# Weight preparation in blocks of 2048 columns in place of 1024, with three staging buffers in place of six

## The chip, the cores and the metric

The kernel runs on all 8 cores of one Trainium2 chip. Each core takes one of the four sequences and every second 128-token tile of it, and computes a whole transformer layer for those tokens; the cores don't exchange data. The metric is the device time of the slowest core in microseconds (us).

## The reference

A layer is an attention block and a feed-forward block, each behind a layer norm and with a residual. Batch 4, 4096 tokens, width 2048, 16 query heads and 4 key/value heads of 128, hidden width 8192.

```python
def ternary_matmul(x, w):
    return jnp.matmul(x, jnp.sign(w).T)
...
xq = activation_quant(rms_norm(x))
g = jax.nn.silu(ternary_matmul(xq, W_g))
u = ternary_matmul(xq, W_u)
p = g * u
return ternary_matmul(p, W_d)
...
x = x + _L0_attn_ref(_layernorm(x, axis=-1), L0_attn_Wq, ...)
x = x + _L0_ffn_ref(_layernorm(x, axis=-1), L0_ffn_W_g, L0_ffn_W_u, L0_ffn_W_d)
```

The three feed-forward weights are used only by their signs and transposed. Turning them into that form is the work that the change touches.

## The kernel before

The program is a list of operations in program order. `Prog.op` (line 71) derives each one's dependencies from the tile keys that it reads and writes, and every engine runs its own operations strictly in that order, with semaphore waits in front. T is TensorE (PE), S is ScalarE (ACT), V is VectorE (DVE), G is GpSimd (POOL) and Y is SyncE (SP). A DMA is issued by the engine that is named, in its place in that engine's order. Eight semaphores go round per queue, so a DMA on POOL also waits for the one issued eight before it (line 81).

*Phase 1* (lines 359 to 398) runs over 32 token tiles t: load x, layer norm, transpose (`transpose16`, line 277), 32 matmuls for K and V (line 379), bias and transposes for K, and the store of V. At the end of each step from t = 1 on stands `drain_prep(per1)` with per1 = 4.

*Phase 2* (lines 437 to 543) runs over the core's own 16 token tiles j: query projection from `Wq_sb`, causal attention over the four groups g, residual, and the store of x1 by a DMA on ACT's queue (line 539). At the end of each j stands `drain_prep(per2)` with per2 = 24 as long as items are left.

*Phase 3* (from line 545, behind a barrier) is the feed-forward block. It reads the prepared weights from the HBM tensors `swg_scr`, `swu_scr` and `swd_scr`.

*The preparation.* `prep_srcs` lists items of 128 rows by 1024 columns: 256 for W_g and W_u in turn, then 128 for W_d, 384 in all. `prep_issue` (line 299) loads an item by a DMA on POOL's queue that casts f32 to bf16 into one of six `wst` buffers. `prep_compute` (line 306) has three operations: eight transposes on PE into the one PSUM bank `wtr` (line 310), one Sign activation on ACT from `wtr` to the one SBUF buffer `wtg` (line 315), and a DMA on POOL's queue from `wtg` to HBM (line 318). `drain_prep` (line 339) issues loads until five items are issued beyond those done, then computes one item.

There is one `wtr` and one `wtg`. So the transposes of an item wait until the Sign of the item before has read `wtr`, and a Sign waits until the store of the item before has read `wtg`. Below, T is the eight transposes and S the Sign activation. Since 124 of the items fall in phase 1 (4 in each of 31 steps), 260 are left for phase 2, which is ten drains of 24 (j = 0 to 9) and one of 20 (j = 10). After a drain PE goes on to the transposes of the next token tile, so all of the drain that stands before PE's last T delays the rest.

Of the kernel before, what the change touches and what calls it, by code (L numbers as in the profile page):

```python
# [7 lines left out]
BF16 = mybir.dt.bfloat16  # L8
I32 = mybir.dt.int32
AX = mybir.AxisListType.X  # L10
AF = mybir.ActivationFunctionType
# [156 lines left out]
def build_program(cfg: Cfg):  # L168
# [3 lines left out]
    E, FH = cfg.E, cfg.FH  # L172
# [9 lines left out]
    d_wg = nc.dram_tensor("w_g", [FH, E], F32, kind="ExternalInput").ap()  # L182
    d_wu = nc.dram_tensor("w_u", [FH, E], F32, kind="ExternalInput").ap()
# [9 lines left out]
    d_sg = nc.dram_tensor("swg_scr", [HT, 128, E], BF16).ap()  # L193
    d_su = nc.dram_tensor("swu_scr", [HT, 128, E], BF16).ap()
# [3 lines left out]
    p = Prog(nc)  # L198
    SB = nc.alloc_sbuf_tensor
    PS = nc.alloc_psum_tensor  # L200

    identb = SB("sb_identb", [128, 128], BF16)
# [18 lines left out]
    wtr = PS("wtr", [128, 1024], BF16)  # L221
    K_kvA, K_kvB = KEY_B[0:2], KEY_B[2:4]
    K_xtr1, K_ktr1, K_wtr = KEY_B[4:6], [KEY_B[6]], [KEY_B[7]]
# [2 lines left out]
    xln_tm = [SB(f"xln_tm{i}", [128, E], BF16) for i in range(2)]  # L226
    xln_fm = [SB(f"xln_fm{i}", [128, E], BF16) for i in range(2)]
    Kd = [SB(f"Kd{g}", [128, NT * 128], BF16) for g in range(G)]
    NWST = 6
    wst = [SB(f"wst{i}", [128, 1024], BF16) for i in range(NWST)]  # L230
    wtg = SB("wtg0", [128, 1024], BF16)
    sb_savedB = (nc.sbuf_base, nc.sbuf_top)
    Wkv_sb = SB("Wkv_sb", [128, EC, 2 * G * 128], BF16)
    ktm = SB("ktm", [128, G * 128], BF16)
# [50 lines left out]
    for sb_t, key, src in ((identb, "identb", d_identb),  # L285
# [4 lines left out]
             writes=[(key,)], dma_q="dY")  # L290
    p.op("S", lambda s: s.mul(bqs[:], bqs[:], RSQ),
         reads=[("bqs",)], writes=[("bqs",)])
    for ech in range(EC):
        p.op("G", lambda g, c=ech: g.dma_start(out=Wkv_sb[:, c, :], in_=d_wkv[c]),
             writes=[("wkv", ech)], dma_q="dG")

    prep_srcs = []

    def prep_issue(k):
        src_ap, scr_ap, ncol, scr_key = prep_srcs[k]  # L300
        wb = k % len(wst)
        p.op("G", lambda g, wb=wb, ncol=ncol, src_ap=src_ap: g.dma_start(
                out=wst[wb][:, 0:ncol], in_=src_ap),
             writes=[("wst", wb)], dma_q="dG")

    def prep_compute(k):
        src_ap, scr_ap, ncol, scr_key = prep_srcs[k]
        wb = k % len(wst)
        nb = ncol // 128
        p.op("T", lambda t, nb=nb, wb=wb: [t.transpose(  # L310
                wtr[:, 128 * c:128 * c + 128],
                wst[wb][:, 128 * c:128 * c + 128],
                identb[:]) for c in range(nb)],
             reads=[("wst", wb), ("identb",)], writes=K_wtr)
        p.op("S", lambda s, nb=nb: s.activation(  # L315
                wtg[:, 0:128 * nb], wtr[:, 0:128 * nb], AF.Sign),
             reads=K_wtr, writes=[("wtg",)])
        p.op("G", lambda g, ncol=ncol, scr_ap=scr_ap: g.dma_start(
                out=scr_ap, in_=wtg[:, 0:ncol]),
             reads=[("wtg",)], writes=[scr_key], dma_q="dG")  # L320

    PW = min(1024, E)
    for ht in range(HT):
        for hf in range(E // PW):
            prep_srcs.append((d_wg[128 * ht:128 * ht + 128, PW * hf:PW * hf + PW],
                              d_sg[ht][:, PW * hf:PW * hf + PW], PW, ("dsg", ht)))
            prep_srcs.append((d_wu[128 * ht:128 * ht + 128, PW * hf:PW * hf + PW],
                              d_su[ht][:, PW * hf:PW * hf + PW], PW, ("dsu", ht)))
    PWD = min(PW, FH)
    for dt in range(DT):  # L330
        for hcg in range(FH // PWD):
# [4 lines left out]
    n_prep = len(prep_srcs)  # L336
    state = {"issued": 0, "done": 0}

    def drain_prep(k):
        while k > 0 and state["done"] < n_prep:  # L340
            while state["issued"] < min(n_prep, state["done"] + 5):
                prep_issue(state["issued"])
                state["issued"] += 1
            prep_compute(state["done"])
            state["done"] += 1
            k -= 1
# [13 lines left out]
    for t in range(NT):  # L360
# [8 lines left out]
        def kv_mms(te, kv=kv, b=b):  # L369
            out = []  # L370
            for c in range(EC):
# [8 lines left out]
             writes=K_kv)  # L380
        p.op("S", lambda s, kv=kv: s.activation(ktm[:], kv[:, 0:512], AF.Copy),
             reads=K_kv, writes=[("ktm",)])
# [3 lines left out]
             reads=[("ktm",), ("identb",)], writes=K_ktr1)  # L386
# [4 lines left out]
             reads=K_ktr1 + [("bkT",)], writes=[("Kd", t)])  # L391
        p.op("V", lambda v, kv=kv, b=b: v.tensor_tensor(vtl[b][:], kv[:, 512:1024],
                                                   bvb[:], ALU.add),
             reads=K_kv + [("bvb",)], writes=[("vtl", b)])
        p.op("S", lambda g, t=t, b=b: g.dma_start(out=d_vs[t], in_=vtl[b][:]),
             reads=[("vtl", b)], writes=[("dvs", t)], dma_q="dA")
        if t >= 1:
            drain_prep(per1)
# [25 lines left out]
    for ech in range(EC):  # L424
        extra = [("ktm",), ("vtl", 0), ("vtl", 1), ("bvb",)] if ech == 0 else []
        p.op("G", lambda g, c=ech: g.dma_start(out=Wq_sb[:, c, :], in_=d_wq[c]),
             writes=[("wq", ech), ("wkv", ech)] + extra, dma_q="dG")
# [10 lines left out]
    for j in range(NO):  # L438
# [5 lines left out]
        def q_mms(te, b=b):  # L444
            out = []
            for c in range(EC):
# [9 lines left out]
             writes=sum(K_qps, []))  # L456
# [4 lines left out]
             reads=sum(K_qps, []) + [("bqs",)], writes=[("Qg",)])  # L461
# [3 lines left out]
        for g in range(G):  # L465
# [6 lines left out]
                 reads=[("dvs", kt) for kt in range(nkt)],  # L472
                 writes=[("vsb", vb)], dma_q="dY")
# [24 lines left out]
            for pp in range(npair):  # L498
                k0 = 2 * pp
                s2b = pp % 2  # L500
                for half in range(2):
# [5 lines left out]
                         reads=[("Kd", k0 + half), ("Qg",)],  # L507
                         writes=[K_s2[s2b][half]])
# [3 lines left out]
                     reads=K_s2[s2b] + [("c127",)],  # L512
                     writes=[("et", k0), ("et", k0 + 1)])
                if pp == npair - 1:
                    for half in range(2):
# [5 lines left out]
                             reads=[("et", kt), ("msk", b)], writes=[("et", kt)])  # L521
                if pp >= 1:
# [7 lines left out]
                 reads=K_den, writes=[("rden", g)])  # L530
# [6 lines left out]
                 reads=K_ops[ob] + [("rden", g), ("xst", b)],  # L537
                 writes=[("x1sb", g)])
        p.op("S", lambda g, j=j: g.dma_start(out=d_x1[j], in_=x1sb[:]),
             reads=[("x1sb", gg) for gg in range(G)],  # L540
             writes=[("dx1", j)], dma_q="dA")
        drain_prep(per2)
    drain_prep(n_prep)

    p.barrier()
# [28 lines left out]
         writes=[("identf",)], dma_q="dY")  # L574
# [3 lines left out]
    for grp in range(NG):  # L578
        for jj in range(GT):
# [4 lines left out]
                 reads=[("dx1", j4)], writes=[("xst", b)], dma_q="dY")  # L584
            for r in range(4):
# [4 lines left out]
                     reads=[("xst", b), ("identf",)], writes=K_x1tr)  # L590
# [3 lines left out]
                     reads=K_x1tr, writes=[("x1f", jj, r)])  # L594
# [4 lines left out]
                 reads=[("t1",)], writes=[("am",)])  # L599
            p.op("V", lambda v: v.reciprocal(st2[:, 7:8], st2[:, 4:5]),  # L600
                 reads=[("am",)], writes=[("ram",)])
            p.op("V", lambda v: v.tensor_scalar(st2[:, 5:6], st2[:, 7:8],
                                                127.0, None, ALU.mult),
                 reads=[("ram",)], writes=[("s",)])
# [3 lines left out]
                 reads=[("am",)], writes=[("rs",)])  # L608
            for c in range(4):
# [4 lines left out]
                     reads=[("t1",), ("s",)], writes=[("t1",)])  # L614
                p.op("V", lambda v, sl=sl: v.tensor_scalar(
                        i32[:], t1[:, sl], MAGIC, None, ALU.subtract),
                     reads=[("t1",)], writes=[("i32",)])
                p.op("V", lambda v, sl=sl: v.tensor_scalar(
                        xq_tm[:, sl], i32[:], st2[:, 6:7], None, ALU.mult),
                     reads=[("i32",), ("rs",)], writes=[("xq_tm",)])  # L620
# [3 lines left out]
                 reads=[("xq_tm",), ("identb",)], writes=K_xqtr)  # L624
# [3 lines left out]
                 reads=K_xqtr, writes=[("xqf", jj)])  # L628
# [3 lines left out]
        for ht in range(HT):  # L632
# [3 lines left out]
                 reads=[("dsg", ht)], writes=[("swg", hb)], dma_q="dA")  # L636
            p.op("S", lambda s, ht=ht, hb=hb: s.dma_start(
                    out=swu_t[hb][:], in_=d_su[ht]),
                 reads=[("dsu", ht)], writes=[("swu", hb)], dma_q="dA")

            def gu(te, wt, pp):
# [5 lines left out]
                 reads=[("swg", hb)] + xq_keys, writes=K_gps[hb])  # L647
            p.op("T", lambda te, hb=hb: gu(te, swu_t[hb], u_ps[hb]),
                 reads=[("swu", hb)] + xq_keys, writes=K_ups[hb])
            p.op("S", lambda s, hb=hb: s.activation(  # L650
                    g_sb[:, 0:NTOK], g_ps[hb][:, 0:NTOK], AF.Silu),
                 reads=K_gps[hb], writes=[("g_sb",)])
# [3 lines left out]
                 reads=K_ups[hb] + [("g_sb",)], writes=[("pg", ht)])  # L656

        pg_keys = [("pg", ht) for ht in range(HT)]
        for dt in range(DT):
# [3 lines left out]
                 reads=[("dsd", dt, h) for h in range(FH // min(1024, FH))],  # L663
                 writes=[("swd", db)], dma_q="dA")
# [4 lines left out]
                 reads=[("swd", db)] + pg_keys, writes=K_dps[db])  # L669
# [3 lines left out]
                 reads=K_dps[db] + x1_keys, writes=[("osb", db)])  # L673
            p.op("Y", lambda g, grp=grp, dt=dt, db=db: g.dma_start(
                    out=d_out[grp, dt], in_=out_sb[db][:]),
                 reads=[("osb", db)], dma_q="dY")
# [76 lines left out]
```

How the kernel before makes its waits and increments, by code:

```python
            def emit_engine(ename, engobj):  # L137
                water = dict.fromkeys(sems, 0)
                for rec in by_eng[ename]:
                    for pr in rec.deps:
                        s, v = pr.sem_val
                        if water[s] < v:
                            engobj.wait_ge(sems[s], v)
                            water[s] = v
                    th = throttle.get(rec.idx)
                    if th is not None and water[th[0]] < th[1]:
                        engobj.wait_ge(sems[th[0]], th[1])
                        water[th[0]] = th[1]
                    insts = rec.emit(engobj)
                    if rec.sem_val is not None:
                        s, v = rec.sem_val
                        last = insts[-1] if isinstance(insts, (list, tuple)) else insts
                        last.then_inc(sems[s], 16 if rec.dma_q else 1)
                for q, owner in (("dY", "Y"), ("dA", "S"), ("dG", "G")):
                    if owner == ename:
                        for i in range(self.NPOOL):
                            if totals[(q, i)] > 0 and water[(q, i)] < totals[(q, i)]:
                                engobj.wait_ge(sems[(q, i)], totals[(q, i)])
```

## Time and profile before

| what | us |
|---|---|
| median of 4 runs (lowest to highest) | 6995.18 (6845.68 to 7225.98) |
| the profiled execution | 6835.93 |
| its span, slowest core (all cores 6799.7 to 6834.4) | 6834.4 |
| PE busy / DVE / ACT / POOL | 4444.5 / 922.7 / 1400.2 / 442.3 |

The profiled execution's time is its span and 1.5 us around it. Busy times are of one core, and overlap; the span is longer than any of them, so the waits between engines decide. The preparation ends at about 2803 us of the span; phase 1 goes up to about 820 us.

### The profile page before, as it was taken

How to read it: one execution, taken by the hardware profiler on the slowest of the kernel's cores; microseconds unless marked ns; L12 is line 12 of the kernel's file. 1: busy time of each engine (PE TensorE's matmuls, PEld its weight loads, DVE VectorE, ACT ScalarE, POOL GpSimd, SP SyncE). 2: the span in 40 equal slices, each digit the busy share in tenths (PEclk: the TensorE clock that was granted, in tenths of full speed). 3: DMA queues.
4: the chain of work that ended last, by engine and by line, in shares of the span. 5: the costliest groups of instructions: out<-in, count | busy, mean ns of one | idle time of the engine just before them, and what ended most of it. 6: DMA issues, size and time to landing. Idle time of an engine off the chain costs nothing.

```text
span 6834.4 us, 82931 instructions; the slowest of 8 cores (6799.7 to 6834.4 us)
## 1 busy us (share of the span) xinstructions
PE 4444.5 (65%) x31680; PEld 2430.2 (36%) x31680; DVE 922.7 (14%) x1744; ACT 1400.2 (20%) x1751; POOL 442.3 (6%) x820
## 2 busy tenths in 40 slices
PE   4555434344443445577568897588984889948899
PEld 2333223333333233455323343233432333423334
DVE  2222200000000000011220001300013000040000
ACT  1222122233332434465410000100001000010000
POOL 1111111111111100000000000000000000000000
PEclk8777656666666677799779998799996999969999
DMA  6666654444444433222123343233431334413344
GB/s 147 134 134 137 134 107 93 95 97 96 98 97 101 95 78 78 59 66 57 45 85 131 136 159 124 75 135 136 152 144 66 132 136 148 154 58 133 136 146 156
DMA packets 341870, 767.06 MB, mean 112 GB/s; under 512 B 166128, under 2 KB 170352, under 8 KB 323056
## 3 DMA queue, kind: packets, MB, share of 16 engines
q10 hardware_dynamic: 89856, 423.66, 17.5%
q0 software_dynamic: 91904, 218.16, 16.8%
q1 hardware_dynamic: 159728, 119.93, 6.3%
q8 instruction: 267, 4.37, 0.3%
q14 instruction: 115, 0.94, 0.0%
HBM read 736.48 MB, written 138.41 MB: 128 GB/s over the span
## 4 chain that ended last, share of the span: by engine, by line
PE 44%; DMA 29%; ACT 12%; issue 8%; DVE 6%; ACTq 1%; POOLq 0%; DVEq 0%; POOL 0%; SPq 0%
PE g_ps L642 14%; DMA swg<-swg_scr 13%; PE d_ps L665 7%; PE x1tr L665 6%; DMA swd_scr<-wtg 5%; ACT wtg L315 5%; ACT etb L509 4%; DMA swg_scr<-wtg 4%; PE o_ps L480 4%; PE q_ps L448 4%; DMA swu_scr<-wtg 4%; PE s L503 3%; PE kvB L373 2%; PE kvA L373 2%; DVE stats L258 1%
## 5 line engine op out<-in xcount | busy, mean ns | idle before, releaser
L310 PE MATMUL wtr<-sb_identb,wst 128*128 128x128 bf16 x3072 | 358.4, 290 | 1216.7 <-ACT wtg L315 1216.7
L642 PE MATMUL g_ps<-xqf,swg 128*128 128x512 bf16 x4096 | 931.8, 381 | 215.3 <-DMA swg<-swg_scr 208.7
L642 PE MATMUL u_ps<-xqf,swu 128*128 128x512 bf16 x4096 | 925.8, 379 | 0.0
L310 PEld LDWEIGHTS wtr<-sb_identb,wst 128*128 128x128 bf16 x3072 | 274.1, 130 | 1291.1 <-issue 1291.0
L315 ACT ACTIVATE wtg<-wtr 128x1024 bf16<-128x1024 bf16 x384 | 393.8, 1025 | 1297.9 <-DMA swd_scr<-wtg 473.4
L642 PEld LDWEIGHTS g_ps<-xqf,swg 128*128 128x128 bf16 x4096 | 383.7, 98 | 762.4 <-issue 342.5
L509 ACT ACTIVATE etb<-s,sb_c 128x1024 bf16<-128x1024 f32 x544 | 594.6, 1113 | 252.1 <-PE s L503 247.2
L480 PE MATMUL o_ps<-v_sb,etb 128*128 128x128 bf16 x4352 | 448.4, 221 | 216.6 <-ACT etb L509 138.2
L642 PEld LDWEIGHTS u_ps<-xqf,swu 128*128 128x128 bf16 x4096 | 400.7, 98 | 483.3
L480 PEld LDWEIGHTS o_ps<-v_sb,etb 128*128 128x128 bf16 x4352 | 384.5, 100 | 413.8 <-issue 408.8
L650 ACT ACTIVATE g_sb<-g_ps 128x512 bf16<-128x512 f32 x256 | 152.9, 597 | 1834.8 <-PE g_ps L642 1834.7
L665 PE MATMUL d_ps<-pgrp,swd 128*128 128x512 bf16 x2048 | 454.5, 383 | 22.0 <-DMA swd<-swd_scr 22.0
L665 PE MATMUL x1tr<-pgrp,swd 128*128 128x512 bf16 x2048 | 447.2, 379 | 0.0
L653 DVE TENSOR_TENSOR pgrp<-u_ps,g_sb 128x512 bf16<-128x512 f32 x256 | 177.1, 692 | 1852.2 <-PE u_ps L642 1852.2
L485 PE MATMUL den_ps<-sb_onesb,etb 128*128 128x1 bf16 x4352 | 418.4, 168 | 0.0
L503 PE MATMUL s<-Qg,Kd 128*128 128x512 bf16 x1088 | 342.8, 408 | 73.7 <-ACT Qg L457 69.1
L485 PEld LDWEIGHTS den_ps<-sb_onesb,etb 128*128 128x128 bf16 x4352 | 371.1, 97 | 14.2 <-issue 9.1
L665 PEld LDWEIGHTS d_ps<-pgrp,swd 128*128 128x128 bf16 x2048 | 201.9, 99 | 270.0 <-issue 33.7
L448 PE MATMUL q_ps<-xln_fm,Wq_sb 128*128 128x128 bf16 x4096 | 249.2, 227 | 73.3 <-DMA Wq_sb<-wq_in 48.1
L665 PEld LDWEIGHTS x1tr<-pgrp,swd 128*128 128x128 bf16 x2048 | 200.3, 98 | 241.8
L282 DVE COPY xln_fm<-xtr 128x2048 bf16<-128x2048 bf16 x48 | 58.7, 1224 | 1629.6 <-PE xtr L278 1629.6
L448 PEld LDWEIGHTS q_ps<-xln_fm,Wq_sb 128*128 128x128 bf16 x4096 | 246.7, 102 | 76.9 <-issue 76.9
(65 smaller groups left out, 2197.7 us busy)
## 6 DMA issues: line engine op xcount, KB each, us to landing
swg<-swg_scr ACTq DMA_DIRECT2D x256, 512.0 KB, 3.6
swu<-swu_scr ACTq DMA_DIRECT2D x256, 512.0 KB, 4.5
swd<-swd_scr ACTq DMA_DIRECT2D x64, 2048.0 KB, 8.2
xst<-x_full SPq DMA_DIRECT2D x32, 1024.0 KB, 6.2
wst<-w_g POOLq DMA_DIRECT2D x128, 256.0 KB, 4.7
wst<-w_u POOLq DMA_DIRECT2D x128, 256.0 KB, 4.7
swg_scr<-wtg POOLq DMA_DIRECT2D x128, 256.0 KB, 2.4
swu_scr<-wtg POOLq DMA_DIRECT2D x128, 256.0 KB, 2.5
```

The lines of the kernel that those rows point to most:

```text
L310: p.op("T", lambda t, nb=nb, wb=wb: [t.transpose(wtr[:, 128 * c:128 * c + 128], wst[wb][:, 128 * c:128 * c + 128], identb[:]) for c in ran ...
L315: p.op("S", lambda s, nb=nb: s.activation(wtg[:, 0:128 * nb], wtr[:, 0:128 * nb], AF.Sign), reads=K_wtr, writes=[("wtg",)])
L373: out.append(te.matmul(kv[:, 512 * half:512 * half + 512], xln_fm[b][:, 128 * c:128 * c + 128], Wkv_sb[:, c, 512 * half:512 * half + 512], ...
L448: out.append(te.matmul(q_ps[h // 4][:, 128 * (h % 4):128 * (h % 4) + 128], Wq_sb[:, c, 128 * h:128 * h + 128], xln_fm[b][:, 128 * c:128 * ...
L480: out.append(te.matmul(o_ps[ob][:, 128 * h:128 * h + 128], etb[:, 512 * kt + 128 * h:512 * kt + 128 * h + 128], v_sb[vb][:, 128 * kt:128 * ...
L485: out.append(te.matmul(den_ps[:, 4 * g + h:4 * g + h + 1], etb[:, 512 * kt + 128 * h:512 * kt + 128 * h + 128], onesb[:, 0:1], start=(st a ...
L503: half=half: te.matmul(s2[s2b][:, 512 * half:512 * half + 512], Kd[g][:, 128 * kt:128 * kt + 128], Qg[:, g, :], start=True, stop=True),
L509: p.op("S", lambda s, k0=k0, s2b=s2b: s.activation(etb[:, 512 * k0:512 * k0 + 1024], s2[s2b][:], AF.Exp, bias=c127[:, 3:4]), reads=K_s2[s2 ...
L642: return [te.matmul(pp[:, 0:NTOK], wt[:, 128 * c:128 * c + 128], xqf[:, NTOK * c:NTOK * c + NTOK], start=(c == 0), stop=(c == EC - 1)) for ...
L650: p.op("S", lambda s, hb=hb: s.activation(g_sb[:, 0:NTOK], g_ps[hb][:, 0:NTOK], AF.Silu), reads=K_gps[hb], writes=[("g_sb",)])
L653: p.op("V", lambda v, ht=ht, hb=hb: v.tensor_tensor(pgrp[:, NTOK * ht:NTOK * ht + NTOK], u_ps[hb][:, 0:NTOK], g_sb[:, 0:NTOK], ALU.mult), ...
L665: p.op("T", lambda te, dt=dt, db=db: [te.matmul(d_ps[db][:, 0:NTOK], swd_t[db][:, 128 * hc:128 * hc + 128], pgrp[:, NTOK * hc:NTOK * hc + ...
```

## The change

Items become 128 rows by 2048 columns, so there are 192. `wst` is three buffers of 2048 columns and `wtg` one of 2048. `prep_compute` runs over an item's two halves of 1024 columns: T and S for each half, through the same `wtr`, and then one store of the whole item. `drain_prep` issues loads until two items are issued beyond those done. per1 becomes 2 and per2 12, so the same columns fall in each drain: 62 items in phase 1, then ten drains of 12 and one of 10.

```diff
-    NWST = 6
-    wst = [SB(f"wst{i}", [128, 1024], BF16) for i in range(NWST)]
-    wtg = SB("wtg0", [128, 1024], BF16)
+    wst = [SB(f"wst{i}", [128, E], BF16) for i in range(3)]
+    wtg = SB("wtg0", [128, E], BF16)
...
+        for h0 in range(0, nb, 8):
+            hn = min(8, nb - h0)
+            p.op("T", lambda t, h0=h0, hn=hn, wb=wb: [t.transpose(
+                    wtr[:, 128 * c:128 * c + 128],
+                    wst[wb][:, 128 * (h0 + c):128 * (h0 + c) + 128],
+                    identb[:]) for c in range(hn)],
+                 reads=[("wst", wb), ("identb",)], writes=K_wtr)
+            p.op("S", lambda s, h0=h0, hn=hn: s.activation(
+                    wtg[:, 128 * h0:128 * (h0 + hn)], wtr[:, 0:128 * hn],
+                    AF.Sign),
+                 reads=K_wtr, writes=[("wtg",)])
...
-    PW = min(1024, E)
+    PW = E
...
-            while state["issued"] < min(n_prep, state["done"] + 5):
+            while state["issued"] < min(n_prep, state["done"] + 2):
```

PE and ACT keep the same instructions in the same order; their waits change. On ACT, in phase 1's step t = 2 of the kernel before, every S (L315) waits for a semaphore sem_dG of POOL's DMA queue, which is the store of the item before:

```order
L395 DMA v_scr<-vtl0 128x512 [waits sem_V]
L315 ACTIVATE wtg0<-wtr 128x1024 [waits sem_T,sem_S,sem_dG3]
L315 ACTIVATE wtg0<-wtr 128x1024 [waits sem_T,sem_S,sem_dG5]
L315 ACTIVATE wtg0<-wtr 128x1024 [waits sem_T,sem_S,sem_dG7]
L315 ACTIVATE wtg0<-wtr 128x1024 [waits sem_T,sem_S,sem_dG1]
L246 ACTIVATE st2<-st2,sb_c127 128x1 [waits sem_V]
```

The same place on ACT in the changed kernel (the line is now L316):

```order
L396 DMA v_scr<-vtl0 128x512 [waits sem_V]
L316 ACTIVATE wtg0<-wtr 128x1024 [waits sem_T,sem_S,sem_dG4]
L316 ACTIVATE wtg0<-wtr 128x1024 [waits sem_T,sem_S]
L316 ACTIVATE wtg0<-wtr 128x1024 [waits sem_T,sem_S,sem_dG6]
L316 ACTIVATE wtg0<-wtr 128x1024 [waits sem_T,sem_S]
L245 ACTIVATE st2<-st2,sb_c127 128x1 [waits sem_V]
```

Only an item's first S waits for a store; its second one waits for PE alone. On PE, the same step before, where each T reads another `wst` buffer:

```order
L310 MATMUL wtr<-sb_identb,wst4 128x128 [waits sem_dG4,sem_T]
L310 MATMUL wtr<-sb_identb,wst4 128x128 x7
L310 MATMUL wtr<-sb_identb,wst5 128x128 [waits sem_dG6,sem_T,sem_S]
L310 MATMUL wtr<-sb_identb,wst5 128x128 x7
L310 MATMUL wtr<-sb_identb,wst0 128x128 [waits sem_dG0,sem_T,sem_S]
L310 MATMUL wtr<-sb_identb,wst0 128x128 x7
L310 MATMUL wtr<-sb_identb,wst1 128x128 [waits sem_dG2,sem_T,sem_S]
L310 MATMUL wtr<-sb_identb,wst1 128x128 x7
L278 MATMUL xtr1<-sb_identb,xln_tm1 128x128 [waits sem_V]
```

The same place on PE in the changed kernel:

```order
L311 MATMUL wtr<-sb_identb,wst2 128x128 [waits sem_dG3,sem_T]
L311 MATMUL wtr<-sb_identb,wst2 128x128 x7
L311 MATMUL wtr<-sb_identb,wst2 128x128 [waits sem_T,sem_S]
L311 MATMUL wtr<-sb_identb,wst2 128x128 x7
L311 MATMUL wtr<-sb_identb,wst0 128x128 [waits sem_dG5,sem_T,sem_S]
L311 MATMUL wtr<-sb_identb,wst0 128x128 x7
L311 MATMUL wtr<-sb_identb,wst0 128x128 [waits sem_T,sem_S]
L311 MATMUL wtr<-sb_identb,wst0 128x128 x7
L277 MATMUL xtr1<-sb_identb,xln_tm1 128x128 [waits sem_V]
```

Each T still waits for the S before it (sem_S); two in turn now read one buffer, and only the first of them waits for a load. On POOL before, loads (L302) and stores (L318) of quarter-megabyte blocks alternate, and the first five loads stand ahead of the first store:

```order
L302 DMA wst0<-w_g 128x1024 [waits sem_dG0]
L302 DMA wst1<-w_u 128x1024 [waits sem_dG1]
L302 DMA wst2<-w_g 128x1024 [waits sem_dG2]
L302 DMA wst3<-w_u 128x1024 [waits sem_dG3]
L302 DMA wst4<-w_g 128x1024 [waits sem_dG4]
L318 DMA swg_scr<-wtg0 128x1024 [waits sem_S,sem_dG5]
L302 DMA wst5<-w_u 128x1024 [waits sem_dG6]
L318 DMA swu_scr<-wtg0 128x1024 [waits sem_S,sem_dG7]
```

The same place on POOL in the changed kernel (loads are L301, stores L320):

```order
L301 DMA wst0<-w_g 128x2048 [waits sem_dG0]
L301 DMA wst1<-w_u 128x2048 [waits sem_dG1]
L320 DMA swg_scr<-wtg0 128x2048 [waits sem_S,sem_dG2]
L301 DMA wst2<-w_g 128x2048 [waits sem_dG3]
L320 DMA swu_scr<-wtg0 128x2048 [waits sem_S,sem_dG4]
L301 DMA wst0<-w_u 128x2048 [waits sem_dG0,sem_T,sem_dG5]
```

Now two loads stand ahead of the first store, and the load of an item k + 1 stands right behind the store of item k - 1.

## Rows read from the trace of the kernel before

**Rows 1.** The page, part 4: the chain that ended last, by line.

```profile
PE g_ps L642 14%; DMA swg<-swg_scr 13%; PE d_ps L665 7%; PE x1tr L665 6%; DMA swd_scr<-wtg 5%; ACT wtg L315 5%; ACT etb L509 4%; DMA swg_scr<-wtg 4%; PE o_ps L480 4%; PE q_ps L448 4%; DMA swu_scr<-wtg 4%; PE s L503 3%; PE kvB L373 2%; PE kvA L373 2%; DVE stats L258 1%
```

**Rows 2.** The page, part 5 (columns: busy us, mean ns | idle before, releaser): Sign.

```profile
L315 ACT ACTIVATE wtg<-wtr 128x1024 bf16<-128x1024 bf16 x384 | 393.8, 1025 | 1297.9 <-DMA swd_scr<-wtg 473.4
```

**Rows 3.** Chain, 956 to 990 us, undisturbed drain (columns: start us, us, what).

```profile
969.12 1.03 ACT wtg L315
...
970.70 2.38 DMA swg_scr<-wtg
...
973.16 1.03 ACT wtg L315
```

**Rows 4.** Timeline of the same item, PE, then POOL (start us, us, what [idle before]).

```profile
970.29 1.01 PE L310 MATMUL wtr<-sb_identb,wst 128*128 128x128 bf16 x8 [3.16 <-ACT wtg L315]
...
970.70 0.54 POOL L318 DMA_DIRECT2D swg_scr<-wtg  x1 [2.96 <-ACT wtg L315]
971.25 0.53 POOL L302 DMA_DIRECT2D wst<-w_u  x1
```

**Rows 5.** Windows: PE busy (x), PEld, DVE, ACT, POOL, PEclk, DMA share, GB/s; the same drain.

```profile
956.75:989.57 32.82, 8.09 (x64) 6.19 (x64) 0.00 (x0) 8.20 (x9) 8.62 (x16) 0.50 0.61 125
```

**Rows 6.** Waits from 908 to 2810 us, phase 2's drains: us in total, times, longest.

```profile
ACT wtg L315 <- DMA swd_scr<-wtg: 473.4, 122, 11.3
...
ACT wtg L315 <- DMA swg_scr<-wtg: 256.3, 66, 10.8
...
ACT wtg L315 <- DMA swu_scr<-wtg: 209.0, 61, 6.0
```

**Rows 7.** Waits from 60 to 800 us, phase 1 (30 steps).

```profile
ACT wtg L315 <- DMA swg_scr<-wtg: 207.0, 60, 6.7
...
ACT wtg L315 <- DMA swu_scr<-wtg: 100.4, 30, 4.5
```

**Rows 8.** Chain of one step of phase 1, 333 to 362 us.

```profile
334.32 0.40 PE ktr L383 x4
...
334.80 0.13 ACT Kd L387
...
346.03 1.03 ACT wtg L315
...
347.20 1.01 PE wtr L310 x8
348.21 1.72 PE xtr L278 x16
```

**Rows 9.** The page, part 6: DMA issues, KB each, median us to landing.

```profile
wst<-w_g POOLq DMA_DIRECT2D x128, 256.0 KB, 4.7
...
swg_scr<-wtg POOLq DMA_DIRECT2D x128, 256.0 KB, 2.4
...
v_scr<-vtl ACTq DMA_DIRECT2D x32, 128.0 KB, 2.1
```

**Rows 10.** Landing times of line L539, the 1 MB stores of x1.

```profile
DMA to landing us min/median/max: 4.8/8.4/10.2
```

**Rows 11.** DMA queue 0 (POOL's), 956.75 to 989.57 us: packets, MB, share.

```profile
q0 software_dynamic: 1753, 4.12, 61.3%
```

**Rows 12.** DMA queue 0, 822 to 846 us, where only Wq_sb is loaded.

```profile
q0 software_dynamic: 1268, 4.65, 103.5%
```

**Rows 13.** Landing times of line L426, the 16 loads of Wq_sb.

```profile
DMA to landing us min/median/max: 5.7/21.9/24.2
```

**Rows 14.** Timeline of ACT, the first items of the drain behind j = 4.

```profile
1553.39 0.34 ACTq L539 DMA_DIRECT2D x_scr<-x1sb  x1
...
1564.56 1.02 ACT L315 ACTIVATE wtg<-wtr 128x1024 bf16<-128x1024 bf16 x1 [9.65 <-DMA swg_scr<-wtg]
1570.66 1.02 ACT L315 ACTIVATE wtg<-wtr 128x1024 bf16<-128x1024 bf16 x1 [5.07 <-DMA swu_scr<-wtg]
```

**Rows 15.** Landing times of line L302, all loads of wst.

```profile
DMA to landing us min/median/max: 4.0/4.7/18.2
```

More of the change, by code:

```diff
@@ L309, in prep_compute @@
         nb = ncol // 128
[L310 to L317, printed above, removed]
+        for h0 in range(0, nb, 8):
[9 more added lines that the diff above has]
+                 reads=K_wtr, writes=[("wtg",)])
         p.op("G", lambda g, ncol=ncol, scr_ap=scr_ap: g.dma_start(
@@ L320, in prep_compute @@
              reads=[("wtg",)], writes=[scr_key], dma_q="dG")
-    PW = min(1024, E)
+    PW = E
     for ht in range(HT):
[L324 to L328, printed above, removed]
+        prep_srcs.append((d_wg[128 * ht:128 * ht + 128, :], d_sg[ht], E,
+                          ("dsg", ht)))
+        prep_srcs.append((d_wu[128 * ht:128 * ht + 128, :], d_su[ht], E,
+                          ("dsu", ht)))
     PWD = min(PW, FH)
```

## The prediction

> **What bounds the kernel now.** I read the views in this order: the chain that ended last, for the share that the change can touch; the group of Sign, for what ACT waits on; the waits of phase 1 and phase 2 apart, since the two place the preparation differently; then the chain and the timeline of a few single items, for the parts of one cycle; last the DMA rows, for sizes that the kernel before doesn't use.
>
> The chain gives the stores `swd_scr`, `swg_scr` and `swu_scr` 5, 4 and 4%, and Sign 5% [rows 1]: together 18% of 6834.4, about 1230 us. Sign itself takes 1.025 us, 384 times; before it ACT is idle for 1297.9 us, mostly until a store has landed [rows 2]. One undisturbed item reads: Sign 1.03, then 0.55 until POOL issues the store, 2.38 until it has landed, and the next Sign starts 4.04 after the last one did [rows 3]. PE's eight transposes take 1.01 and run beside the store [rows 4], so they cost nothing now; the granted clock there is 0.50, which is 1.2 of 2.4 GHz [rows 5]. So the cycle is Sign plus store, and neither PE, POOL nor the loads end it: every wait of Sign in the drains that counts here is on a store.
>
> How many stores stand in the path? In phase 2 the last transposes of a drain wait for the Sign before them, and PE then goes on; so a drain of 24 exposes 23 stores, the last of 20 exposes 19: 10 x 23 + 19 = 249. The waits show just that many, 122 + 66 + 61, with 473.4 + 256.3 + 209.0 = 938.7 us, mean 3.77 [rows 6]. In phase 1 there are 60 + 30 waits in 30 steps, 307.4 us, mean 3.42 [rows 7], three per step; but PE leaves for the next token tile after the fourth T, which needs only the third Sign (Sign, 0.14, T for 1.01, then `xtr` at once [rows 8]), so the third wait lies beside the K and V matmuls. Two per step are exposed, 62 in 31 steps.
>
> **What the change removes.** Half of the stores. A drain of 12 large items exposes 11, the drain of 10 exposes 9: 10 x 11 + 9 = 119 in place of 249. In phase 1 it is one per step, 31 in place of 62. POOL issues 384 DMAs fewer, at about 0.54 each [rows 4], but POOL waits anyway, and its part is in the 0.55 and 2.38 already, so nothing more is counted.
>
> **What it adds, first: transposes in the path.** An item's second T waits for its first Sign (one `wtr`), and its second Sign for that T, with no store to run beside. The price is 0.14 from Sign to PE and 1.01 for T [rows 8], and 0.10 from PE to ACT: the four `ktr` transposes start at 334.32, are 0.38 to 0.40 long, and the ACT instruction behind them starts at 334.80 [rows 8]. That makes 1.25. At the end of a drain or step such a T was exposed before as well. So the new ones are 130 - 11 = 119 in phase 2, 149 us, and 62 - 31 = 31 in phase 1, 39 us. Queued behind the second T on PE are the next item's T and, at the end, the next token tile; that wait is the 1.25 itself.
>
> **Second: a larger store.** No store of 512 KB from POOL's queue is in the trace. A quarter megabyte lands in 2.4 us [rows 9]. Below: 128 KB of V take 2.1 [rows 9], so 128 KB more cost 0.3, and 256 KB more 0.6. Next, the quickest 1 MB store of x1 lands in 4.8 [rows 10]: three times 256 KB more for 2.4, 0.8 each. Above: in the quiet stretch the queue's packets fill 61.3% of 32.82 us, 20.1 us for 4.12 MB, which is 7.86 pairs of a load and a store, 2.56 each [rows 11]; where only loads run, 103.5% of 24 us move 4.65 MB, 1.40 per 0.262 MB [rows 12]; so a store takes 2.56 - 1.40 = 1.16 of transfer, and at worst adds 1.2. Far above, the median x1 store, under load, lands in 8.4 [rows 10]: (8.4 - 2.4) / 3 = 2.0. I take 0.8, since the 1 MB store is the only larger one that I have, and its quickest landing is the one least under load. Below zero is excluded: the same bytes and more go through the same queue.
>
> The Trainium skill, page "DMA: Bandwidth & Descriptors", section on the anatomy of one DMA on the SWDGE path, fits a transfer as about 2.0 us fixed plus its bytes at 436 GB/s. By it a store of 256 KB takes 2.6, near the 2.4 of rows 9, and the added half 0.6 by estimate; the forecast below would then be 150 x 0.2 = 30 us lower, about 6567.
>
> **Third: the prefetch.** The load of item k + 1 now stands behind the store of item k - 1, issued 0.55 after it [rows 4]. One undisturbed cycle of a large item, from that store's issue: landed at 2.38 + 0.8 = 3.18, Sign at 3.26, T 0.14 later and up to 5.44, second Sign from 5.54 to 6.57, next store issued at 7.12, landed at 10.30, next Sign at 10.38. The cycle is 7.12, against 2 x 4.04 = 8.08. The T of item k + 1 must start 1.01 + 0.10 before that, at 9.27, so its load may take 9.27 - 0.55 = 8.7 us to land. A half-size load takes 4.7 behind its store [rows 9]; 0.262 MB more cost 1.40 [rows 12], and the larger store ahead of it 0.8 to 1.2: 6.9 to 7.3. The first Wq load, of the new size, took 5.7 [rows 13]. So I put this edit at nothing, hidden by the store of the item between, with 1.4 to 1.8 us to spare. In phase 1 a load has the K and V matmuls as well. At a drain's start the items 0 and 1 have long been loaded, as five were before.
>
> **Fourth: contention.** The first stores of a drain run beside the store of x1, which is issued ahead of the first Sign, and other traffic: 9.65 and 5.07 in place of 3.01 [rows 14]. A quiet wait is 973.16 - (969.12 + 1.03) = 3.01 [rows 3]; 249 of those are 749.5, so 189 us of the 938.7 are disturbance. If it goes with the number of waits, 119 x (3.77 + 0.8) = 544 remain; if it is a fixed number of bytes that must pass at each drain's start, 119 x 3.81 + 189 = 643. Both have a reason, rows 14 the second one, scattered longer waits the first; I take the middle.
>
> **The sum.** Phase 2: 938.7 - 544 - 149 = 246, or 938.7 - 643 - 149 = 147; middle 197. Phase 1: 62 x 3.42 = 212, less 31 x (3.42 + 0.8) = 131, less 39: 42. Together 239. The profiled execution took 6835.93 us, so the forecast is 6597 us. That execution lies 2.3% below the median of 6995.18 and 10 us below the lowest of the runs; the forecast is to be read against the former. Phase 3 and attention get the same instructions and the same data and stay as they are. The forecast's own range: added 0.6 and the better contention case, 246 + 42 + 30 = 318, 6518; added 1.2 and the worse one, 147 + 42 - 60 = 129, 6707.
>
> **Rivals.** *The store costs by its bytes.* If the added half takes 2.0 (median x1 store, rows 10) or doubles the landing (2.4), 150 x 1.2 = 180 or 150 x 1.6 = 240 us of the gain go: 6777 to 6837, no change. For it: all eight cores load and store at the same time, and 9.65 stands in rows 14. Against it: the quiet stretch has the queue idle 39% of the time [rows 11], and the x1 median is measured at the busiest moment.
>
> *The load comes late (slower).* With one item loaded ahead, PE may find `wst` empty in the drains. Each us that the load lands after 8.7 then adds 1 us to 119 cycles; the gain is gone at 8.7 + 239 / 119 = 10.7, and it is slower by 2% (137 us) from 11.9. At 12: 6597 + 3.3 x 119 = 6990. For it: a load has taken 18.2 [rows 15], and the Wq loads, in a full queue, 21.9 [rows 13]. Against it: the median is 4.7, and the queue holds one load and one store per cycle, about 2 x 1.40 of transfer for the one and 2 x 1.16 for the other [rows 11, 12] in a cycle of 7.12. The Trainium skill, same page, rules for kernel authors, wants a DMA issued early and waited for late; the change goes against that, and the page gives no price.
>
> *More than the sum.* The disturbance goes with the number of waits, 49 us below the middle, and the exposed T runs at the higher of the two clock levels, half as long, 119 x 0.5 = 60. Then 6597 - 109 = 6488. For it: PE's bursts are closer together than before. Against it: PE is still idle for half of the cycle and more.
>
> **Chances.** The forecast 0.68, more than the sum 0.10, costs by bytes 0.14, late loads 0.08. Something over 2% (137 us, about what a measurement of this kernel tells from no change) is reached by the first two but for the forecast's lowest edge: faster 0.78, within 2% 0.14, slower 0.08. The range goes from 6490, a little under the forecast's own, to 6770, just short of the rival by bytes.
>
> **What would show it.** Right: about 150 exposed waits of Sign on stores, mean about 4 to 4.6 us; large stores landing in 3.0 to 3.6; a quiet cycle of 7.1; PE not waiting for `wst`; phase 1 shorter by about 42 us. Wrong: stores landing in over 4.4, or PE waiting for loads of `wst` within drains, or load landings over 9 us.

## The result and the profile after

The changed kernel took 6887.62 us at the median of 7 runs (6619.16 to 6954.07), the kernel before, in 10 runs beside it, 7062.93 (6835.21 to 7308.92). In many executions of both, the cores of a die run at a lower granted clock (0.776 to 0.807 in place of 0.829 to 0.832 in the median one of the changed kernel), so here and below executions, or dies, without that are compared: the ratio is 0.9687, 95% interval 0.9664 to 0.9710, which on 6835.93 is 214 us less. The profile below is of core 1: span 6608.1 in place of 6834.4, 226 us less. The forecast was 239 less.

Sign of the changed kernel, from part 5 of the page [before: rows 2]:

```profile
L316 ACT ACTIVATE wtg<-wtr 128x1024 bf16<-128x1024 bf16 x384 | 393.7, 1025 | 927.6 <-DMA swg_scr<-wtg 274.1
```

The same 384 Signs, with 370 us less idle time before them. One quiet item, from the chain of 917 to 942 us (columns as in rows 3):

```profile
917.95 1.03 ACT wtg L316
918.98 0.14 issue
919.12 1.03 PE wtr L311 x8
...
920.28 1.03 ACT wtg L316
...
921.42 0.49 issue
921.92 3.00 DMA swu_scr<-wtg
...
925.00 1.03 ACT wtg L316
```

The cycle is 7.05 for 2048 columns, against 2 x 4.04 [rows 3]. The T between the two Signs is now a link of the chain, 920.28 - 918.98 = 1.30, and a store of twice the size lands in 3.00, not 2.38. The waits from 860 to 2600 us, phase 2 [before: rows 6]:

```profile
ACT wtg L316 <- DMA swd_scr<-wtg: 266.4, 58, 10.9
...
ACT wtg L316 <- PE wtr L311: 175.1, 131, 4.2
ACT wtg L316 <- DMA swg_scr<-wtg: 155.6, 33, 9.9
ACT wtg L316 <- DMA swu_scr<-wtg: 103.0, 27, 4.5
PE wtr L311 <- DMA wst<-w_d: 91.3, 43, 3.8
PE wtr L311 <- DMA wst<-w_u: 65.7, 27, 3.3
PE wtr L311 <- DMA wst<-w_g: 49.9, 21, 4.1
```

Waits on stores: 118, 525 us, mean 4.45, for 249 and 938.7 before. Sign now waits for PE too. PE waits 91 times, 207 us, for a load; in the kernel before it never does in this stretch. The large loads and stores land in (part 6 of core 1's page, KB each, median us):

```profile
wst<-w_g POOLq DMA_DIRECT2D x64, 512.0 KB, 7.0
...
swu_scr<-wtg POOLq DMA_DIRECT2D x64, 512.0 KB, 3.0
```

Where the time went: PE's transposes from the first to the last start, first before, then changed (from the views of `wtr`; min/median/max ns of one ahead):

```profile
L310 PE MATMUL wtr<-sb_identb,wst x3072: 216/311/314, 68.1 to 2799.3; 128*128 128x128 bf16 x192
```

```profile
L311 PE MATMUL wtr<-sb_identb,wst x3072: 216/311/314, 66.6 to 2571.2; 128*128 128x128 bf16 x192
```

The last one starts 228 us earlier, and what follows is as long as before (4035 and 4037 us). The first matmul of the queries, before and then changed:

```profile
869.73 10.48 PE L448 MATMUL q_ps<-xln_fm,Wq_sb 128*128 128x128 bf16 x149 [48.13 <-DMA Wq_sb<-wq_in]
```

```profile
851.22 2.08 PE L449 MATMUL q_ps<-xln_fm,Wq_sb 128*128 128x128 bf16 x18 [52.58 <-DMA msk<-mask_tab]
```

So phase 1 gave 18.5 us and phase 2 1929.6 - 1720.0 = 210. In phase 1 one wait per step is left, and K and V got dearer. Waits from 60 to 780 us, 30 steps:

```profile
ACT wtg L316 <- DMA swg_scr<-wtg: 114.7, 30, 4.1
...
ACT wtg L316 <- PE wtr L311: 66.3, 60, 1.3
```

Windows of `kvA`, 15 of the 32 steps, before and then changed (columns as in rows 5):

```profile
60.00:780.00 720.00, 118.39 (x480) 48.80 (x480) 10.37 (x15) 8.96 (x15) 0.74 0.62 135
```

```profile
60.00:780.00 720.00, 140.82 (x480) 54.05 (x480) 10.37 (x15) 8.96 (x15) 0.72 0.56 137
```

The 32 matmuls of a step take 118.39 / 15 = 7.9 us before and 140.82 / 15 = 9.4 changed, though nothing in them was edited. Two groups of the kernel before that follow each other, and one of the changed kernel (windows of the line of the K and V matmuls; PE busy, PEld, PEclk, DMA share, GB/s):

```profile
153.79:162.51 8.72, 8.72 (x32) 3.40 (x32) 0.81 0.69 169
178.38:185.46 7.08, 7.07 (x32) 3.04 (x32) 1.00 0.68 107
```

```profile
342.59:352.04 9.45, 9.45 (x32) 3.59 (x32) 0.74 0.82 209
```

The same group of the changed kernel in three stretches (windows of `kvB`):

```profile
342.59:346.59 4.00, 4.00 (x10) 1.43 (x11) 0.00 (x0) 0.00 (x0) 0.50 1.01 199
346.59:347.59 1.00, 1.00 (x4) 0.32 (x3) 0.00 (x0) 0.00 (x0) 0.57 0.63 115
347.59:352.09 4.50, 4.45 (x21) 1.84 (x19) 0.00 (x0) 0.00 (x0) 1.00 0.69 238
```

A group takes 7.07 us at a granted clock of 1.00 (2.4 GHz) throughout, and longer by what it spends at 0.50 (1.2 GHz). Before, 16 of the 32 groups run at 1.00 from start to end, and the others at 0.73 to 0.84 on the mean; in the changed kernel only the first two do, and the others start at 0.50 and have 0.74 to 0.76. Length times clock is the same, 7.05 and 7.02 us on the mean of the 31 groups behind the first, so the clock makes the whole difference: these 31 take 289 us in place of 246, 43 more.

### The profile page after: what moved, and what is told of

Same layout as the page of the kernel before. It is cut to its first block, busy times and chain, and to the rows that moved or that the text cites. A ratio compares the mean times of both kernels' runs of the same rounds, so it can differ in the third digit from the quotient of the medians.

```text
span 6887.2 us, 81592 instructions; the slowest of 8 cores (6584.2 to 6887.2 us)
## 1 busy us (share of the span) xinstructions
PE 4877.0 (71%) x31680; PEld 2526.5 (37%) x31680; DVE 922.5 (13%) x1744; ACT 1400.6 (20%) x1751; POOL 231.3 (3%) x436
## 4 chain that ended last, share of the span: by engine, by line
PE 60%; DMA 15%; ACT 12%; issue 6%; DVE 6%; ACTq 1%; DVEq 0%; POOLq 0%; POOL 0%; SPq 0%
PE g_ps L643 15%; PE u_ps L643 10%; PE d_ps L666 8%; PE x1tr L666 7%; ACT wtg L316 5%; DMA swg<-swg_scr 5%; ACT etb L510 4%; PE o_ps L481 4%; PE q_ps L449 4%; DMA swd_scr<-wtg 3%; DMA swg_scr<-wtg 3%; PE s L504 3%; PE wtr L311 3%; PE kvA L374 2%; PE kvB L374 2%
## 5 line engine op out<-in xcount | busy, mean ns | idle before, releaser
L643 PE MATMUL g_ps<-xqf,swg 128*128 128x512 bf16 x4096 | 1061.9, 419 | 94.5 <-DMA swg<-swg_scr 72.7
L643 PE MATMUL u_ps<-xqf,swu 128*128 128x512 bf16 x4096 | 1058.7, 418 | 0.0
L643 PEld LDWEIGHTS g_ps<-xqf,swg 128*128 128x128 bf16 x4096 | 412.0, 104 | 739.5 <-issue 607.6
L643 PEld LDWEIGHTS u_ps<-xqf,swu 128*128 128x128 bf16 x4096 | 431.5, 105 | 583.4 <-issue 430.2
L316 ACT ACTIVATE wtg<-wtr 128x1024 bf16<-128x1024 bf16 x384 | 393.7, 1025 | 943.0 <-DMA swd_scr<-wtg 280.4
L666 PE MATMUL d_ps<-pgrp,swd 128*128 128x512 bf16 x2048 | 525.2, 425 | 21.7 <-DMA swd<-swd_scr 21.7
L666 PE MATMUL x1tr<-pgrp,swd 128*128 128x512 bf16 x2048 | 516.6, 420 | 0.0
L666 PEld LDWEIGHTS d_ps<-pgrp,swd 128*128 128x128 bf16 x2048 | 218.2, 107 | 323.9 <-issue 261.1
L666 PEld LDWEIGHTS x1tr<-pgrp,swd 128*128 128x128 bf16 x2048 | 216.5, 106 | 294.7 <-issue 227.6
L622 PE MATMUL xqtr<-sb_identb,xq_tm 128*128 128x128 bf16 x256 | 29.9, 310 | 363.0 <-DVE xq_tm L619 363.0
```

What stands on the lines that cost most here:

```text
L316: p.op("S", lambda s, h0=h0, hn=hn: s.activation(wtg[:, 128 * h0:128 * (h0 + hn)], wtr[:, 0:128 * hn], AF.Sign), reads=K_wtr, writes=[("wt ...
L643: return [te.matmul(pp[:, 0:NTOK], wt[:, 128 * c:128 * c + 128], xqf[:, NTOK * c:NTOK * c + NTOK], start=(c == 0), stop=(c == EC - 1)) for ...
L666: p.op("T", lambda te, dt=dt, db=db: [te.matmul(d_ps[db][:, 0:NTOK], swd_t[db][:, 128 * hc:128 * hc + 128], pgrp[:, NTOK * hc:NTOK * hc + ...
```

## The experiments

Times are spans of core 1 unless said otherwise; a ratio is to the kernel before, run beside it.

**The prefetch.** Two kernels change the depth alone, one on either block size.

```diff
-            while state["issued"] < min(n_prep, state["done"] + 2):
+            while state["issued"] < min(n_prep, state["done"] + 3):
```

> Edit: the changed kernel with loads issued three items ahead in place of two (the third wst buffer is there already). In the changed kernel PE waits 91 times, 207 us in all, for a load of wst. Theory A (these waits lie beside the store, 1.4 us of slack to the next Sign): PE waits for loads almost never, and the time stays, 0 to 10 us below the changed kernel, ratio to before about 0.968. Rival B (the shorter prefetch holds gain back): the time falls by 40 to 200 us, ratio 0.94 to 0.963.

The span is 6611.8, the ratio 0.976 (0.944 to 1.009), too wide to decide; the profile does. PE's waits for `wst` are gone, while the waits of Sign on stores are 650.5 us in all against 643.5: theory A. What stood beside a store was worth nothing.

```diff
-            while state["issued"] < min(n_prep, state["done"] + 5):
+            while state["issued"] < min(n_prep, state["done"] + 2):
```

> Edit: the kernel before, 1024 columns and six buffers, with loads issued two items ahead in place of five: the change's prefetch alone. A load may land 4.8 us after its issue before the next Sign is late (issue of the store before it, 2.46 to the Sign, 1.58 to the next issue, 2.46 to the Sign behind, less 1.11 for T, less 0.55), and the median landing is 4.7. Theory A (a load costs only what it lands later than that): 0 to 60 us slower than before, ratio 1.000 to 1.009. Rival B (loads are late as a rule with so few ahead): over 137 us slower, ratio above 1.02.

The span is 7000.9, 166 us longer than before; the ratio 1.029 (0.990 to 1.068) is too wide to decide, so the profile has to. Waits of the whole span:

```profile
PE wtr L310 <- DMA wst<-w_g: 419.7, 85, 9.7
PE wtr L310 <- DMA wst<-w_d: 404.1, 113, 9.7
...
ACT wtg L315 <- PE wtr L310: 300.9, 75, 6.2
```

No wait of T for a load is in the same view of the kernel before: rival B. The median had been no measure: a landing of 4.7 at a limit of 4.8 means that many are late, and loads and stores then run into each other (stores of w_g land in 2.9 in place of 2.4). So the short prefetch costs 166 us with small blocks and nothing with large ones, since a large block's cycle gives its load 8.7 us for 6.4 to 7.0.

**The store's wait.** Two `wtg` in the kernel before:

```diff
+        gb = k % 2
...
-             reads=K_wtr, writes=[("wtg",)])
+             reads=K_wtr, writes=[("wtg", gb)])
```

> Edit: the kernel before with two wtg buffers of 1024 columns, used in turn, so that a Sign waits for the store two items back; blocks and prefetch as before. Theory A (the store's landing behind one wtg is what the drains wait for): the wait between two Signs falls from 3.01 to the 1.31 that T costs, and the transfers allow one item per 2.6 us; phase 2 gains about 238 x 1.3 = 310 us, phase 1 62 x 2.1 = 130, so ratio 0.935 to 0.955, below the changed kernel. Rival B (the DMA queue sets the pace, and a store only lands later): stores land in 3.5 us and more, at most 150 us gained, ratio above 0.978.

The span is 6388.4, the ratio 0.940 (0.919 to 0.960): theory A, 446 us. Stores do land later (4.3 to 4.8), so part of rival B's mechanism is there: Sign still waits 611 us for stores in all, for 1257 before.

**The exposed T.** The second half goes through another PSUM bank:

```diff
+            tr, K_tr = ((wtr, K_wtr), (ktr1, K_ktr1))[(h0 // 8) % 2]
```

> Edit: the changed kernel with an item's second half transposed into the PSUM bank of ktr1, which is idle in the drains, so that the second T doesn't wait for the first Sign. Theory A (the exposed T costs 1.31 in phase 2 and 0.90 in phase 1, and nothing hides behind it): 119 x 1.31 + 31 x 0.90 = 184 us below the changed kernel, ratio to before 0.940 to 0.947; the cycle is 5.75 and loads are just in time (7.0 to 7.2 against 7.75). Rival B (the load becomes the bound once T is gone): half of it or less, ratio 0.955 or more, and the first Sign of an item waits on PE, PE on wst.

The span is 6269.3, 339 us below the changed kernel, not 184. The extra is in phase 1, where the queries start at 670.6, 181 us earlier. One step's chain, 400 to 440 us:

```profile
400.01 0.85 PE ktr L312 x8
400.86 1.37 PE xtr L277 x16
...
403.69 7.08 PE kvA L375 x32
...
413.33 0.92 ACT wtg L317
...
414.34 1.03 ACT wtg L317
```

The Signs follow each other at once, and PE, whose last T now needs only the first item's second Sign, leaves before any store has landed. I had taken the T out of the chain and forgotten that the step's last store goes with it: 31 x (0.90 + 3.82) = 146 us. Nearly all of the rest is the clock: 14 of the 32 groups of K and V matmuls run at 1.00 throughout again, and the 31 behind the first take 246 us, 43 less than in the changed kernel. In phase 2 the gain is 155 us; there 119 x 1.31 and the last store of 11 drains were due, about 197. What is missing shows as waits for loads (Sign's waits on `wtr` and `ktr`, 78 us from 680 to 2250).

With the load three ahead again:

> Edit: e4_large_two_banks with loads issued three items ahead in place of two. In e4 PE waits 614 us in all for loads of wst, its drains take 829.8 us on core 1, 48 more than 978.7 less 119 x 1.31 less 11 stores of 3.7 that are no longer exposed at a drain's end. Theory A (those 48 us are loads that land too late with two ahead): PE hardly waits for loads, drains take 770 to 795 us, 35 to 60 us below e4, ratio to before 0.910 to 0.918. Rival B (the DMA queue is full and the stores slow down instead): less than 15 us, ratio as e4's, 0.920.

The span is 6228.8, 40 us below e4's, the time 6262.79 against 6312.11, one execution of each. The gain has the size of theory A, but all of it is in phase 1, where the queries start at 630.4 in place of 670.6. From there to the last transposes it is 1565 us in both kernels: PE's waits for loads are gone, and stores land in 3.8 to 4.1 at the median in place of e4's 3.1 to 3.7, as rival B says. Neither was right alone.

**Both buffers.**

> Edit: e3_small_two_wtg (1024 columns, six wst, five loads ahead, two wtg) with the PSUM banks wtr and ktr1 in turn as well, so that neither a store nor a Sign stands between two transposes. Theory A (then the transfers set the pace, 2.56 us per item): drains of 24 x 2.56 = 61 us and some 12 of disturbance, 760 to 820 us in all, phase 1 steps of 17.5 to 18 us as in e4, ratio to before 0.900 to 0.918. Rival B (quarter-megabyte stores pay their fixed part in the queue, so small blocks stay behind large ones): drains of over 830 us, ratio above 0.922.

6266.28 in one execution, 0.917 of 6835.93: theory A in total, as good as large blocks. The drains are rival B's, over 830 us: from the queries to the last transposes it takes 1570 us, 5 more than e4 with its 829.8 of drains. Stores land in 4.5 to 5.9 and are the wait again, 800 us in all.

> Edit: e4_large_two_banks with two wtg of 2048 columns in turn and two wst in place of three (as much SBUF as the changed kernel), loads two items ahead. No store and no second T is waited for; a load is issued behind the store two items back. Theory A (loads then set the pace: 0.55 + 6.6 from the store to the landing, then T 1.01, Sign 1.03 twice and 0.55 to the next but one store's issue, 10.4 us for two items): drains of about 65 us, 700 to 760 us in all, ratio to before 0.900 to 0.912. Rival B (transfers, 5.1 us per item, and landings get longer the more is under way): drains stay at 75 us as in e4, ratio 0.917 or more.

The spans of cores 0 to 3 are 6205.1 to 6234.4, 0.91 of before. The ten full drains take 68 to 82 us, nearer to 75 than to 65; Sign waits for no store any more, but 532 us for `wtr`, and PE 554 for loads: loads set the pace, as A says, but they land later than it had (7.8 to 9.1 at the median, for 6.6).

**x1's store behind the drain** (the changed kernel, line 540 moved below `drain_prep(per2)`):

> Edit: the changed kernel with the store of x1 issued behind the drain in place of ahead of it. The first store wait of a drain is 9.2 us on the mean of core 1 in the changed kernel, against 3.7 in quiet, and 8.9 before. Theory A (the 1 MB of x1 is what the first store shares the engines with): the first wait falls by about 3 us in each of 11 drains, 30 us in all, ratio to before 0.963 to 0.966. Rival B (it is the loads of the next tile, x_own and V): the first wait stays above 8, 0 to 10 us, ratio 0.967 to 0.969.

The spans of cores 4 to 7 are 6564.2 to 6584.5, against 6584.2 to 6608.1 of the changed kernel's cores 0 to 3: some 24 us less, all in phase 2. The size is nearly theory A's, its cause only a part: the first wait of a drain fell by 1.2 us and not by 3, from about 9.3 to 8.0 on the mean of four cores, some 14 us in 11 drains. The other part is a row of the changed kernel that vanished:

```profile
ACT wtg L316 <- DVE x1sb L532: 40.6, 11, 4.1
```

The DMA's issue stands in ACT's order and waits for DVE, and the first Sign waited behind it, 3.7 us in each drain. Now it waits some 2.1 for PE in its place, which is about 17 us less in 11 drains.

**Another queue for the stores.**

```diff
-        p.op("G", lambda g, ncol=ncol, scr_ap=scr_ap: g.dma_start(
+        p.op("Y", lambda g, ncol=ncol, scr_ap=scr_ap: g.dma_start(
```

> Edit: the changed kernel with the stores of wtg issued from SP's queue in place of POOL's; loads stay on POOL. In the changed kernel a quiet store wait is 3.70, of which 0.55 to 0.65 is from Sign to the issue and 3.0 the landing. Theory A (part of the fixed cost of a store is POOL's issue, 0.54 each): the wait falls to about 3.1, 150 x 0.6 = 90 us below the changed kernel, and the load behind is no longer held up by the store's issue, ratio to before 0.950 to 0.960. Rival B (the landing is the transfer and its receipt, whoever issues it): less than 20 us, ratio 0.965 to 0.969.

7109 us, ratio 1.038 (1.035 to 1.041): neither theory. Core 1 is 490 us behind the changed kernel, 178 of them in phase 1, where DVE also waits 189 us for x's loads (on SP's queue too, see e10 below), and 307 in phase 2. Timeline of one item in a drain:

```profile
1135.58 1.02 ACT L316 ACTIVATE wtg<-wtr 128x1024 bf16<-128x1024 bf16 x1 [1.31 <-PE wtr L311]
1135.97 0.53 POOL L301 DMA_DIRECT2D wst<-w_u  x1 [9.93 <-PE wtr L311]
1136.74 0.32 SPq L320 DMA_DIRECT2D swg_scr<-wtg  x1
...
1143.76 1.02 ACT L316 ACTIVATE wtg<-wtr 128x1024 bf16<-128x1024 bf16 x1 [7.16 <-DMA swg_scr<-wtg]
```

The load now waits for PE's T alone, is issued 0.77 ahead of the store and is under way beside it; the store lands in 6.9. On POOL's queue the load stood behind the store. Whether it is the common queue or the mere order of issue that kept the store short, this run doesn't tell, since it changes both.

> Edit: e6_large_two_banks_depth3 with the stores of wtg on SP's queue. In e6 a store lands in 4.0 us at the median, against 3.0 in the changed kernel. Theory A (in e6 the store stands behind a load in POOL's queue): on its own queue it lands in 3 us or less, the 11 exposed waits of each drain fall by about 1 to 1.5 us, 110 to 180 us below e6's 6245, ratio to before 0.885 to 0.900. Rival B (the 16 DMA engines are shared whatever the queue): 0 to 50 us, ratio 0.905 to 0.914.

Ratio 0.9455 (0.938 to 0.953), some 185 us slower than e6 (6447.0 the quickest): worse than either theory. All of the loss is in phase 1, 252 us; from the queries to the last transposes it takes 1517 us, 49 less than in e6, a part of what theory A had. In phase 1 x's loads are issued from SP too, in its order, and so behind a store that waits for the last Sign of a step. DVE waits for them (60 to 880 us):

```profile
DVE stats L239 <- DMA xst<-x_full: 366.9, 29, 15.1
```

In e6 there is no such wait. The same run shows that SP's queue is not slow by itself:

```profile
swg_scr<-wtg SPq DMA_DIRECT2D x64, 512.0 KB, 7.0
swu_scr<-wtg SPq DMA_DIRECT2D x64, 512.0 KB, 3.0
```

In phase 1 a step's store of w_g has a load issued 1.0 ahead of it and lands in 8.1 at the median; its store of w_u has none just ahead and lands in 2.9.

> Edit: e10 with the store of x1 issued behind the drain, as in e8_x1_store_late. In e8 the first Sign of a drain no longer waited 3.7 us behind the issue of that store on ACT's queue (40.6 us in 11 drains), and the time fell by about 30. Theory A (that wait is in the path of PE): 25 to 45 us below e10. Rival B (with a faster drain the store of x1 delays the next tile's loads instead): no gain over e10.

0.9367 (0.934 to 0.940). Its two comparable executions, 6414.68 and 6418.14, are 31 us below the two of e10 in which the dies agree (6447.0 and 6448.32): theory A. So the stores stay on POOL's queue:

> Edit: e6_large_two_banks_depth3 with the store of x1 issued behind the drain: the two edits that were seen to gain, stores left on POOL's queue. Theory A (the first Sign's wait behind x1's issue is in the path here as well, 32.8 us in e6): 20 to 35 us below e6's 6229 to 6261, ratio to before 0.905 to 0.912. Rival B (the first item's store no longer leads and the gain is lost to the next tile's loads): as e6, 0.912 to 0.916.

6236.41 and 6225.71 us, about 0.911 of 6835.93, 26 and 37 us below e6's one execution and 6% below the changed kernel: theory A. No whole execution here was quicker; e7's cores 0 to 3 are as quick (6205 to 6234 for 6183 to 6235).

## Why the prediction was right, and where it was not

The direction, the chain and, of the profiled execution, the size held: 239 us forecast, 226 in the profile, 214 by the ratio. That the parts add up so well is partly luck. By its steps:

- *The forecast is to be read against the profiled execution.* This step failed: it put the distance from that execution to the median at nothing. The measured median, 6887.62, lies 118 us above the range (6490 to 6770). The seven executions are three of 6619.16 to 6638.97, inside the range, and four of 6887.62 to 6954.07, and the median is one of the four. That distance stood in the table, 6835.93 against a median of 6995.18 and a highest of 7225.98, and the range took in none of it. Adding the 159 us would not have been enough (6756); the two measured medians are 175 us apart. Why an execution falls among the longer ones no run here shows.
- *A quiet cycle of 7.12.* 7.05. The added half of a store cost 0.62, not 0.8; the nearest row was the small V store (0.6), not the 1 MB store that I chose. The Trainium skill, page "DMA: Bandwidth & Descriptors", section on the anatomy of one DMA on the SWDGE path, gives the bytes 436 GB/s, 0.6 for 256 KB by estimate; the trace agrees with its 0.62. The exposed T cost 1.31 against 1.25 in phase 2, but 0.90 in phase 1, where T itself takes 0.61 in place of 1.01 and comes soon after the K matmuls.
- *"A drain of 24 exposes 23 stores."* Wrong by one: the last T needs S number 23, so the wait ahead of the 24th Sign lies beside what follows, just as the prediction said of phase 1. 238 were exposed, and the last waits of the 11 drains, 36 us, were counted too much.
- *The middle of the two contention cases, 593 us.* The waits are 525 (118 of them), by the first case 544 with 0.8 and 119 x (3.77 + 0.62) = 522 with the measured store. The total is the first case's, its mechanism is not. The first wait of a drain stayed as it was, 9.05 us before and 9.21 changed, which is 66 and 61 us over the quiet waits of 3.01 and 3.70 in 11 drains: the fixed part of the second case. The others' excess fell from 123 to 28 us, by more than their number; why is open.
- Phase 2 by corrected terms: 938.7 - 36 - 525 - 119 x 1.31 = 222, less 11 us by which the matmuls of the attention got longer (PE is busy with `q_ps`, `s`, `o_ps` and `den_ps` for 774.2 and 785.2 us between the same two points); measured 210. The errors of the last two steps are of opposite sign, so the 197 forecast is near by luck.
- *Phase 1, 42 us.* Its exposed waits gave more, 208.7 before less 118.5 for stores and 27.9 for T, 62; K and V took 43 back, by the clock, which the prediction left out. 19 remain; measured 18.5.
- *The prefetch at nothing.* Right (e1), with the slack as worked out: loads of 6.4 to 7.0 for 6.9 to 7.3. But "PE not waiting for `wst`" was a bad sign to look for: PE waited 207 us, beside the store in all but one wait, where T came last and Sign waited 4.2. The late-load rival is real where the slack is gone (e2).

## What to carry to other kernels

Count what a serial chain waits for at both ends of a loop: which instruction lets the next stage go decides whether the last wait is exposed. A prefetch can be cut only as far as the cycle leaves slack over the slow landings, not over the median; larger blocks buy that slack and halve the number of waits, and a second buffer saved twice as much here (446 us for 226) without a larger block. What a buffer's release waits for should be issued ahead of the prefetch. And a forecast made from one execution has to say how far that one lies from the median by which the change will be measured.

## What the runs showed of the hardware

A store was short where no load was issued just ahead of it: one of 512 KB landed in 3.0 us with the load issued behind it on POOL's queue, and in 6.9 with the store on SP's queue and the load issued 0.77 ahead of it on POOL's. SP's queue by itself is not the cause, since e10's stores of w_u in phase 1 land in 2.9 there. The DMA that waits for its data holds the engine that issues it: the issue of x1's store cost the Sign behind it 3.7 us in each drain. The 32 K and V matmuls of a step took 7.07 us at a granted clock of 1.00 and 9.2 to 9.5 where they started at 0.50, as nearly all do in the changed kernel and half of them before. The idle stretches of PE before a group don't settle it: in the kernel before, the groups at 153.79 and 178.38 both follow stretches of 3.5 and 3.1 us between transposes, one at 0.81 and one at 1.00. In the changed kernel the stretches are 1.3 and 3.9, and why the low level is the rule there was not tried and stays open.
